# Loading and splitting layer 0's rows earlier, sharing the adapter picks with ScalarE, and reordering two updates of a two-layer kernel

## The edit

- SyncE's queue: the two rows of the bias `bb` and the rows of `r_raw` (Bmat twice, b0) come before x instead of behind it and behind two pieces of Wb.
- ACT copies half of the picked adapters of A0 and B0 (batches 4 to 7), which VectorE did alone. ACT's picks of A0, and the wait for A0, stand ahead of its four A1 loads.
- ACT makes `r1` directly behind the first half of U; Pool makes `r2` and splits the bias before the `partition_all_reduce` and no longer behind it.
- ACT copies the chosen rows of U into `r1` and splits Wb in another order; the high part of `b1` is made before x1 of t = 1.
- VectorE takes q (part 1) and the low part of Wb (part 2) later, splits `b1` before h, and makes x1 of batch 1 before it quantises t = 0.
- TensorE does `update(0, ...)` in one piece, and `update(1, ...)` inside the first half of t = 1's product. `lora_a(0)` moves back by two pieces, and the warm-up is 34 transposes, not 44.

```diff
--- before.py
+++ after.py
@@ -26,7 +26,7 @@
 NL = NM + NE
 CG = 4
 XST = 6
-WARM_UP = 44
+WARM_UP = 34
 MAGIC = 1.5 * 2.0 ** 23
 QMAX = 127.0
 TINY = 2.0 ** -126
@@ -150,7 +150,7 @@
                                                           sem("lora_zero"))
         expand_made, r1_made, r2_made = sem("expand_made"), sem("r1_made"), sem("r2_made")
         b_picked, a1_picked, a0_picked, sel_made = sem("b_picked"), sem("a1_picked"), sem("a0_picked"), sem("sel_made")
-        a1_turned = sem("a1_turned")
+        a1_turned, b_picked_act, a0_picked_act = sem("a1_turned"), sem("b_picked_act"), sem("a0_picked_act")
         bx_done, bx_read = sem("bx_done"), sem("bx_read")
         p_step, p_copied = sem("p_step"), sem("p_copied")
         lg_done, amax_ready, gmax_ready = sem("lg_done"), sem("amax_ready"), sem("gmax_ready")
@@ -240,23 +240,22 @@
             for b in range(KH):
                 adapter = sp.value_load(ids_s[0:1, NB + b:NB + b + 1], min_val=0, max_val=NA1 - 1)
                 sp.dma_start(rows_of(a1_rows, b), A1[bass.ds(adapter, 1)].rearrange("a r d -> (a r) d")).then_inc(a1_in, 16)
+            for row in (2 * RZ, 3 * RZ):
+                sp.dma_start(bb_in[row:row + 1, :], bb.rearrange("(o n) -> o n", o=1)).then_inc(bb_loaded, 16)
+            sp.wait_ge(rows_zero, 1)
+            sp.dma_start(r_raw[0:RZ, :], Bmat).then_inc(rows_in, 16)
+            sp.dma_start(r_raw[2 * RZ:3 * RZ, :], Bmat).then_inc(rows_in, 16)
+            sp.dma_start(r_raw[48:49, :], b0.rearrange("(o n) -> o n", o=1)).then_inc(rows_in, 16)
             for b in range(NB):
                 sp.dma_start(odd_piece(b), x[b, :, 1]).then_inc(xo_in[b], 16)
             sp.dma_start(xr[0][:, 0, :, :], x[0, :, 0]).then_inc(xe_in[0], 16)
             load_w0(6)
             load_w0(7)
-            sp.wait_ge(rows_zero, 1)
-            sp.dma_start(r_raw[0:RZ, :], Bmat).then_inc(rows_in, 16)
-            sp.dma_start(r_raw[2 * RZ:3 * RZ, :], Bmat).then_inc(rows_in, 16)
-            sp.dma_start(r_raw[48:49, :], b0.rearrange("(o n) -> o n", o=1)).then_inc(rows_in, 16)
             sp.dma_start(rt[:, :, :], RT).then_inc(rt_in, 16)
             sp.dma_start(kept_s[:, :], kept).then_inc(kept_in, 16)
             for i in range(2 * KH):
                 half, rows, cols = wb_part(i)
                 sp.dma_start(wb_raw[:, rows, cols], Wb[half, :, rows, :]).then_inc(wb_in[i], 16)
-                if i == 1:
-                    for row in (2 * RZ, 3 * RZ):
-                        sp.dma_start(bb_in[row:row + 1, :], bb.rearrange("(o n) -> o n", o=1)).then_inc(bb_loaded, 16)
             for b in range(NB):
                 adapter = sp.value_load(ids_s[0:1, NB + b:NB + b + 1], min_val=0, max_val=NA1 - 1)
                 sp.dma_start(rows_of(b1_raw, b), B1[bass.ds(adapter, 1)].rearrange("a r d -> (a r) d")).then_inc(b1_in, 16)
@@ -331,8 +330,6 @@
 
             nc.gpsimd.memset(lora_r[:, :].bitcast(F32), 0.0).then_inc(lora_zero, 1)
             nc.gpsimd.memset(q[:, :, :], 0.0).then_inc(q_zero, 1)
-            pool.wait_ge(amax_ready, 2)
-            nc.gpsimd.partition_all_reduce(gmax[:, :], amax[:, :], P, bass.bass_isa.ReduceOp.max).then_inc(gmax_ready, 1)
             pool.wait_ge(r1_made, 1)
             nc.gpsimd.tensor_tensor(r2[:, :], r_raw[:, :], r1[:, :].bitcast(F32), ALU.subtract).then_inc(r2_made, 1)
 
@@ -346,6 +343,8 @@
             nc.gpsimd.tensor_tensor(lora_r[3 * RZ:3 * RZ + 1, :], bb_in[3 * RZ:3 * RZ + 1, :],
                                     lora_r[3 * RZ:3 * RZ + 1, :].bitcast(F32), ALU.subtract).then_inc(bb_split, 1)
             pool.wait_ge(bb_split, 1)
+            pool.wait_ge(amax_ready, 2)
+            nc.gpsimd.partition_all_reduce(gmax[:, :], amax[:, :], P, bass.bass_isa.ReduceOp.max).then_inc(gmax_ready, 1)
 
             def low_of_x1(t, half):
                 pool.wait_ge(x1_high, split_order(t, half))
@@ -388,6 +387,11 @@
             act.wait_ge(masks, 5)
             nc.scalar.copy(first_act[:, :], ident[:, 0:1])
             act.wait_ge(ids_in, 16)
+            chosen = [act.value_load(ids_s[0:1, b:b + 1], min_val=0, max_val=NA0 - 1) for b in range(KH, NB)]
+            act.wait_ge(a0_in, 16)
+            for b in range(KH, NB):
+                last = nc.scalar.copy(a0_s[:, :, b, :], a0_raw[:, bass.ds(chosen[b - KH], 1), :, :].rearrange("p a k r -> p (a k) r"))
+            last.then_inc(a0_picked_act, 1)
             for b in range(KH, NB):
                 adapter = act.value_load(ids_s[0:1, NB + b:NB + b + 1], min_val=0, max_val=NA1 - 1)
                 act.dma_start(rows_of(a1_rows, b), A1[bass.ds(adapter, 1)].rearrange("a r d -> (a r) d")).then_inc(a1_in, 16)
@@ -474,28 +478,32 @@
                     cols = slice(half * HALF, (half + 1) * HALF)
                     nc.scalar.activation(a_bf[:, cols], quant[:, cols], ACT.Copy, bias=-MAGIC).then_inc(abf_ready, 1)
 
+            act.wait_ge(b0_in, 16)
+            for b in range(KH, NB):
+                nc.scalar.copy(bt[:, :, b, 0:RK], b0_raw[:, bass.ds(chosen[b - KH], 1), :, :].rearrange("p a k r -> p (a k) r")
+                               ).then_inc(b_picked_act, 1)
             high_of_u(0)
+            act.wait_ge(rows_in, 48)
+            nc.scalar.copy(r1[:, :], r_raw[:, :]).then_inc(r1_made, 1)
             copy_ut(0)
             for b in range(NB):
                 read_bx(b)
-            act.wait_ge(rows_in, 48)
-            nc.scalar.copy(r1[:, :], r_raw[:, :]).then_inc(r1_made, 1)
             act.wait_ge(e1_in, 1)
             nc.scalar.activation(prob[:, :, :], logit[:, :, :], ACT.Exp).then_inc(e1_out, 1)
             read_even(0)
             act.wait_ge(e2_in, 1)
             nc.scalar.activation(gate[:, :, :], gate[:, :, :], ACT.Exp, scale=-2.0).then_inc(e2_out, 1)
             high_of_u(1)
+            rows_of_r1(0)
             high_of_wb(0)
-            high_of_wb(1)
             act.wait_ge(marks_set, 2)
             act.wait_ge(wt_done, 1)
             nc.scalar.copy(wt_s[:, :], pH[0:NB * NE, 0:P]).then_inc(wt_copied, 1)
             act.wait_ge(wt_copied, 1)
             mask_weights(0)
-            rows_of_r1(0)
             copy_ut(1)
             factor_of_c(0)
+            high_of_wb(1)
             high_of_c(0)
             rows_of_r1(1)
             act.wait_ge(qu_done, 1)
@@ -503,16 +511,14 @@
             high_of_wb(2)
             high_of_x1(0, 0)
             high_of_wb(3)
-            high_of_wb(4)
             high_of_x1(0, 1)
-            high_of_wb(5)
-            high_of_wb(6)
-            high_of_wb(7)
+            for i in range(4, 2 * KH):
+                high_of_wb(i)
+            act.wait_ge(b1_in, 16 * NB)
+            nc.scalar.copy(b1[:, 0, :], b1_raw[:, :]).then_inc(b1_high, 1)
             high_of_x1(1, 0)
             high_of_x1(1, 1)
             cast_h(0)
-            act.wait_ge(b1_in, 16 * NB)
-            nc.scalar.copy(b1[:, 0, :], b1_raw[:, :]).then_inc(b1_high, 1)
             mask_weights(1)
             read_even(1)
             factor_of_c(1)
@@ -583,7 +589,7 @@
             nc.vector.tensor_copy(selu[:, 1, 96 + RK:P], ident[:, 0:RK])
             nc.vector.tensor_copy(ident_r[:, :], ident[:, :]).then_inc(selu_made, 1)
             dve.wait_ge(ids_in, 16)
-            chosen = [dve.value_load(ids_s[0:1, b:b + 1], min_val=0, max_val=NA0 - 1) for b in range(NB)]
+            chosen = [dve.value_load(ids_s[0:1, b:b + 1], min_val=0, max_val=NA0 - 1) for b in range(KH)]
 
             def low_of_u(half):
                 dve.wait_ge(u_high, half + 1)
@@ -592,11 +598,11 @@
                                         ).then_inc(u_split, 1)
 
             dve.wait_ge(a0_in, 16)
-            for b in range(NB):
+            for b in range(KH):
                 last = nc.vector.tensor_copy(a0_s[:, :, b, :], a0_raw[:, bass.ds(chosen[b], 1), :, :].rearrange("p a k r -> p (a k) r"))
             last.then_inc(a0_picked, 1)
             dve.wait_ge(b0_in, 16)
-            for b in range(NB):
+            for b in range(KH):
                 nc.vector.tensor_copy(bt[:, :, b, 0:RK], b0_raw[:, bass.ds(chosen[b], 1), :, :].rearrange("p a k r -> p (a k) r")
                                       ).then_inc(b_picked, 1)
             for part_of in range(2):
@@ -751,24 +757,24 @@
             make_c(0)
             low_of_c(0)
             low_of_wb(1)
-            take_q(1)
             make_x1(0, 0)
             make_x1(0, 1)
             low_of_first_x1(0)
-            low_of_wb(2)
             make_x1(0, 2)
             make_x1(0, 3)
+            low_of_wb(2)
             low_of_first_x1(1)
+            take_q(1)
             for i in range(3, 2 * KH):
                 low_of_wb(i)
-            low_of_h(0)
             dve.wait_ge(b1_high, 1)
             nc.vector.tensor_tensor(b1[:, 1, :], b1_raw[:, :], b1[:, 0, :].bitcast(F32), ALU.subtract).then_inc(b1_split, 1)
+            low_of_h(0)
             make_c(1)
             low_of_c(1)
-            quantise(0)
             for c in range(4):
```

(31 more changed lines are left out.)

## What the kernel has to compute

```python
# layer 0
u  = (x @ B0[ids0].T) @ A0[ids0].T             # rank 16, one of 8 adapters a batch
H  = u @ W0.T + b0                             # 1024 x 1024
z  = u @ A                                     # rank 32
lg = 0.5 * H[odd rows, :8] / max|H...| + 0.5 * (z[odd rows] @ LiMEs.T) / max|...|
g  = soft top-2 of softmax(lg)                 # one set of 8 weights for two rows
x1 = x + H + ((z * (g @ LiMEs)) @ Bmat) * 0.5
# layer 1
y  = x1 @ Wb.T + bb + (x1 @ A1[ids1].T) @ B1[ids1].T     # rank 16, one of 32 adapters
s  = max|y| of the row / 127
a  = round(y / s)                              # int8
out = x1 + (a @ W8.T) * s * weight_scale
```

## Baseline

| | us |
|---|---|
| time, median of 3 runs (342.57 to 347.83) | 343.86 |
| the profiled execution's own time | 345.61 |
| its span in the profile | 343.8 |
| PE busy, 94% of the span | 324.6 |
| PE weight load busy, 77% | 265.6 |
| DVE busy, 42% | 145.7 |
| POOL busy, 27% | 92.2 |
| ACT busy, 22% | 73.9 |

### Profiler output for the unedited kernel

How to read it: one execution, slowest core, us unless ns; L and a number is a source line. 1 busy time by engine, 2 the same in 40 slices (tenths; PEclk the granted TensorE clock), 3 DMA queues, 4 the chain that set the end, 5 groups by cost and what they waited for, 6 DMA issues and landing times.

```text
span 343.8 us, 5318 instructions
## 1 busy us (share of the span) xinstructions
PE 324.6 (94%) x2073; PEld 265.6 (77%) x2073; DVE 145.7 (42%) x330; ACT 73.9 (22%) x152; POOL 92.2 (27%) x84
## 2 busy tenths in 40 slices
PE   7889956997999999999999999999999999999994
PEld 7448655866888888888888888888888888888894
DVE  5231645765334181417141724172417241634064
ACT  1002544610412140213011301131112111211010
POOL 3000080140502052205320531153114411441135
PEclk9999986898999999999999999999999999999999
DMA  7999951156151324232423232423241313030314
GB/s 235 348 378 363 376 168 61 23 202 189 23 86 31 122 49 136 49 122 47 127 55 126 46 112 64 132 47 102 67 139 38 107 61 87 15 101 0 92 32 184
DMA packets 32112, 40.77 MB, mean 119 GB/s; under 512 B 18885, under 2 KB 19141, under 8 KB 31960
## 3 DMA queue, kind: packets, MB, share of 16 engines
q1 hardware_dynamic: 14920, 33.88, 30.0%
q10 hardware_dynamic: 17024, 4.46, 6.8%
q0 software_dynamic: 144, 2.10, 1.6%
HBM read 23.85 MB, written 8.39 MB: 94 GB/s over the span
## 4 chain that ended last, share of the span: by engine, by line
PE 79%; DVE 4%; issue 1%; ACT 1%; POOL 1%; POOLq 0%; DVEq 0%; ACTq 0%
PE pY L944 15%; PE pY L946 15%; PE pY L945 15%; PE acc L1001 14%; PE pG L922 2%; PE pG L921 2%; DVE wb_lo L696 2%; PE pY L979 2%; PE acc L944 1%; PE acc L945 1%; PE pG L816 1%; PE acc L946 1%; PE pY L955 1%; PE pT L1017 1%; PE pH L934 1%
## 5 line engine op out<-in xcount | busy, mean ns | idle before, releaser
L944 PE MATMUL pY<-wb_hi,x1h 128*128 128x512 f32 x224 | 91.2, 407 | 0.0
L946 PE MATMUL pY<-wb_hi,x1h 128*128 128x512 f32 x224 | 87.7, 392 | 0.0
L945 PE MATMUL pY<-wb_lo,x1h 128*128 128x512 f32 x224 | 87.4, 390 | 0.0
L353 POOL TENSOR_TENSOR x1h<-xr,x1h 128x512 fp32r<-128x512 f32 x30 | 39.3, 1329 | 103.9 <-ACT x1h L446 103.9
L360 POOL TENSOR_TENSOR xr<-scaled,xr 128x512 f32<-128x512 f32 x28 | 35.7, 1288 | 103.4 <-DVE scaled L744 103.4
L721 DVE TENSOR_REDUCE mag<-pY 128x1 f32<-128x512 f32 x30 | 20.6, 689 | 81.1 <-PE pY L979 81.1
L1001 PE MATMUL acc<-a_t,w_t 128*128 128x256 bf16 x448 | 51.3, 273 | 0.0
L946 PEld LDWEIGHTS pY<-wb_hi,x1h 128*128 128x128 f32 x224 | 42.0, 188 | 9.4
L944 PEld LDWEIGHTS pY<-wb_hi,x1h 128*128 128x128 f32 x224 | 42.1, 188 | 9.2
L1001 PEld LDWEIGHTS acc<-a_t,w_t 128*128 128x128 bf16 x448 | 42.7, 98 | 8.0 <-issue 3.3
L945 PEld LDWEIGHTS pY<-wb_lo,x1h 128*128 128x128 f32 x224 | 42.3, 189 | 7.2
(11 more groups left out here) (171 smaller groups left out, 325.1 us busy)
## 6 DMA issues: line engine op xcount, KB each, us to landing
xr<-in_x_dram SPq DMA_DIRECT2D x16, 512.0 KB, 4.0
out_dram<-xr SPq DMA_DIRECT2D x15, 512.0 KB, 3.1
w_t<-in_W_dram SPq DMA_DIRECT2D x8, 512.0 KB, 10.2
wb_raw<-in_Wb_dram SPq DMA_DIRECT2D x8, 512.0 KB, 12.8
xst<-in_x_dram SPq DMA_DIRECT2D x6, 512.0 KB, 12.0
w_t<-in_W_dram POOLq DMA_DIRECT2D x1, 2048.0 KB, 8.7
lora_r<-b SPq DMA_DIRECT2D x24, 64.0 KB, 2.5
r<-ub SPq DMA_DIRECT2D x21, 64.0 KB, 2.3
```

The lines of the kernel that those rows point to most:

```text
L353: nc.gpsimd.tensor_tensor(x1h[:, t % 3, ks, 1, :], xr[(t // 2) % 3][:, t % 2, ks, :], x1h[:, t % 3, ks, 0, :].bitcast(F32), ALU.subtract). ...
L944: nc.tensor.matmul(y_bank(t, half)[:, :], hi, wb_hi[:, k, cols], start=(k == 0), stop=False)
L945: nc.tensor.matmul(y_bank(t, half)[:, :], hi, wb_lo[:, k, cols], start=False, stop=False)
L946: nc.tensor.matmul(y_bank(t, half)[:, :], lo, wb_hi[:, k, cols], start=False, stop=False)
```

## Expected

The prediction took TensorE's opening stretch, before about 90 us, as the bound. It summed 5.5 + 3 + 3.5 - 2 = 10 us off 343.9 and forecast 334 us, range 329 to 341 us.

## Measured

| | before | after |
|---|---|---|
| time, median | 345.25 us (342.57 to 347.83, 4 runs) | 333.8 us (333.07 to 334.12, 4 runs) |
| span of the profiled execution | 343.8 us | 331.3 us |
| mean granted clock in it | 0.978 | 0.992 |

What follows compares the result with a forecast made beforehand.

Steps and rivals of the forecast that it cites:

- The bound: From about 90 us on TensorE hardly idles, so the end moves only by what the opening stretch loses.
- The main cause: Opening: Pool subtracts r 7.33 us after its reduction, holding up ACT's copies; earlier, layer 1 starts near 51.5, gaining about 5.5 us.
- The clock: Matmuls behind the opening's waits should run at the full clock more often, worth some 3 us.
- The two moved updates: One-piece update lets Wb's splits run ahead, moved update fills the 2.06 us wait at 81.32: 3 to 4 us.
- The head, the step that failed: ACT's four A1 loads issued only near 10.5 us, behind the picks, while TensorE already waited for these rows: 2 us charged.
- The other side: Pool pays a 7.33 us switch between amax and gate, delaying the opening 7 us: about 346 us (within 2%: chance 0.20).

## Review

### Why the prediction was right

**The bound.** It held that only the opening stretch could move, since TensorE runs nearly without idle time from about 90 us on. From the start of t = 2's product (93.55 us before, 81.01 after) to the end the kernel took 250.25 us before and 250.29 after. All of the gain lies ahead of that. Below, the head is what lies ahead of `mixing(0)` (44.45 us before, 45.38 after), and the middle what lies between that and t = 2's product (49.10 before, 35.63 after).

**The main cause: Pool's order around its reduction.** The prediction read in the profile that the subtraction for `r2` began 7.33 us behind the reduction over partitions, and that ACT's copies of r and of u_t, and TensorE behind them, waited for it. With Pool's order (and with it the place of one copy on ACT) undone in the changed kernel, TensorE's 3.62 us wait and the half clock behind it came back and the kernel took 338.96 us instead of 333.8; with this part and the early rows alone in the old kernel it took 340.07 us instead of 345.74. So 5.2 to 5.7 of the 11.45 us are this part, and in the middle some 3.6 of it are the wait and 1.7 the product behind it (3.78 us instead of 2.05). The early rows are its condition: in the old kernel ACT could make r1 only at 35.88 us, when the rows had landed, and in the new one at 19.83. They weren't run without Pool's new order. But that the data came early isn't enough: with r1 made at 20.9 us but the subtraction behind the reduction, it began at 45.43 us, 7.78 us after the reduction's end. The predicted starts were near 45 us for the q product, 47 for c and 51.5 for layer 1's first matmuls; measured were 45.80, 48.02 and 51.86. Predicted gain at that point 5.5 us, measured 57.01 - 51.86 = 5.15. VectorE's part of the split of c was also faster without Pool beside it, as foreseen. Before, and after:

```profile
49.76 1.83 DVE L676 TENSOR_TENSOR c<-c_raw,c 48x256 fp32r<-48x256 f32 x1 [0.47 <-ACT c L418]
...
47.54 0.42 DVE L682 TENSOR_TENSOR c<-c_raw,c 48x256 fp32r<-48x256 f32 x1 [0.75 <-ACT c L422]
```

In the other kernels the same instruction took 1.56 and 1.84 us where Pool was splitting the bias during it, and 0.42 where it was not.

The Trainium skill, "GPSIMD Engine Reference", section "2.1 Instruction dispatch", says that the first call of a freshly loaded kernel pays about 6 us more for loading code, with no instruction of it in the profile. The gaps here, 7.33 and 7.78 us with nothing recorded, look alike and are somewhat longer. That code is loaded in them isn't shown by any run here.

**The clock.** The prediction gave 3 us for matmuls that would run at the full clock. The mean granted clock rose from 0.978 to 0.992. Stretch by stretch, the clock stood at half for some 13.6 us before, 1.5 of them idle, and for 3.4 us after, 0.3 of them idle; as an estimate from that, matmuls gave back (12.1 - 3.1) / 2 = 4.5 us. In the old kernel with transposes put into its waits, the waits stayed, the clock stayed up, and it took 343.01 us instead of 345.74. So the term is real and its size, 2.7 to 4.5 us, lies about the predicted one; a part of what the clock gives is lost again in waits for VectorE (1.05 us for c and 0.61 for the low part of Wb in the filled kernel).

The Trainium skill, "TensorE: Matmul & The Clock Gate", section "What's actually happening", knows two states, 1.2 and 2.4 GHz, set by how busy the engine has been. The trace agrees: behind the 3.62 and 3.34 us waits of the old kernel the granted clock was 0.50, and a product of 16 matmuls took 3.68 us instead of 2.05.

**The two moved updates.** The prediction gave 3.5 us for the earlier splits of Wb and the filled 2.06 us wait together. With the first update in two pieces again the middle was 2.1 us longer, and the kernel took 336.71 us; with the second update back behind the bias product it was 4.0 us longer, and the kernel took 338.98 us. Together that is some 6 us, more than the 3.5; but it holds the half clock too, which the prediction counted apart. Moving the second update gives more than the wait it covers, because without it TensorE waits 2.88 us for the B1 rows (which land 8.35 us after their split) and then runs at half the clock. Pool's part and the two updates, undone one by one, add up to 13.3 us by the medians and to 11.0 us in the middle, beside the 13.5 us by which it became shorter in all. The 2.5 us left are the other reorderings and what the parts do to each other; these weren't separated.

**The head, the step that failed.** The prediction charged 2 us, because ACT's four A1 loads would be issued only near 10.5 us, behind the picks, so that the rows for which TensorE already waited would land later. They were issued from 5.59 us on, and the rows landed earlier, not later: at 18.85 us instead of 19.53. The head became 0.93 us longer for another reason. TensorE starts U at 7.81 us instead of 11.16, so its wait for the A1 rows grows from 1.24 to 3.91 us, and behind it the clock is at half until 22.0 us. From the landing of the rows to the product behind the four matmuls with W0 it takes 4.26 us instead of 2.74. That is -0.68 + 1.52 us, nearly all of the 0.93.

With ACT's loads put back in front of its picks, U starts at 10.55 us and the rows land at 19.33, so their issue on ACT doesn't set the landing. But the wait is 1.67 us, the clock stays up, TensorE is through this stretch 1.04 us earlier, and the kernel took 331.96 us instead of 333.8. So the order on ACT does cost something like the charge (1.8 us by the medians, which the ratios don't resolve), by the clock behind a longer wait and not by late rows. SyncE's four A1 loads, issued from 6.96 to 11.46 us behind eight loads of 512 KB and one of 168 KB, are what is left as the cause of the landing: with ACT's loads in front SyncE's were issued 0.44 us later, and the rows came 0.48 us later. Moving them wasn't tried.

The earlier start of U comes from sharing the picks. VectorE's picks before, the U matmuls behind them, and VectorE's picks after:

```profile
9.56 1.04 DVE L596 COPY a_s<-a_raw 128x128 f32 x7 [3.19 <-issue]
...
11.16 7.13 PE L846 MATMUL pY<-w_t,a_s 128*128 128x512 f32 x16 [1.34 <-DVE a_s L596]
...
7.12 0.64 DVE L602 COPY a_s<-a_raw 128x128 f32 x4 [0.75 <-issue]
```

A0 lands 3.3 to 3.8 us after its issue at 1.15, near 4.5 to 5 us, in the old kernel too. There VectorE's picks began only at 9.56 us, behind 3.19 us in which its row shows nothing; with four adapter numbers to read instead of eight they begin at 7.12, behind 0.75 us. That fits some 0.6 us for each number read into a register, and so does ACT, which in the kernel with the A1 loads first stood for 2.27 us ahead of its picks with four such reads. So the start gained more by the fewer reads (2.44 us) than by the fewer copies (1.3 us for all eight). No run has the shared picks alone.

**The other side.** The prediction's rival had Pool pay the same 7 us ahead of the reduction once vector work came first, for 346 us. The reduction began 0.24 us after its input was ready (0.14 us before), so nothing was lost there, and the time of 346 us failed. But Pool had been idle for 8.94 us ahead of it: a price of 7 us could have been paid unseen, and this run doesn't tell whether there is one.

**The sum.** Predicted and measured: start of layer 1 5.5 (5.15 with the head's loss already in it, 6.08 without), clock and updates 6.5 (7.39 from there to t = 2's product), head -2 (-0.93). The first two are not cleanly parted: the first update now stands in one piece ahead of layer 1's first product, some 1.9 us of work and waiting that lay behind its first eight matmuls before. The prediction said 10 us; the medians say 11.45, the spans of the two profiled executions 12.5. A head that was charged too much and updates that were credited too little err on the same side, within the range. That the time itself, 333.8 us, is so near to the predicted 334 is luck: the kernel before measured 345.25 us beside it, not the 343.9 from which the prediction counted.

### What to carry to other kernels

Look at what an engine does behind a special instruction: work that others wait for goes ahead of it, and such an idle stretch may fall where nobody needs the engine. A short wait of TensorE in a dense stretch costs its own length and can cost slower matmuls behind it (it did behind 3.62, 3.34 and 2.06 us in the old kernel, and did not behind waits of 2.12 and 1.67 us in two variants of the new one), so fill it with work that has to be done anyway, as the second update does here. An earlier start is worth nothing if the next thing on the path comes when it came before; here U started 3.35 us earlier, the A1 rows came only 0.68 us earlier, and the longer wait brought the clock down.

### What was not expected of the hardware

The clock also fell where TensorE had not waited. In the old kernel with filled waits, the row of TensorE is full from 26 to 36 us and the granted clock is 0.50 from 31 to 34 us. Columns: stretch, length, busy time (instructions) of PE, PEld, DVE, ACT, POOL, then clock, DMA share and GB/s.

```profile
29.00:30.00 1.00, 1.00 (x13) 0.94 (x16) 0.00 (x0) 0.01 (x1) 0.00 (x0) 1.00 1.06 422
30.00:31.00 1.00, 1.00 (x32) 0.79 (x33) 0.95 (x3) 0.27 (x1) 0.00 (x0) 0.79 1.02 406
31.00:32.00 1.00, 1.00 (x26) 0.99 (x24) 0.00 (x0) 0.27 (x1) 0.00 (x0) 0.50 1.06 393
```

Small matmuls run there: the expansion (40x48) and the projections (128x32 by 128). The 96 matmuls of the odd projections took 4.50 us instead of 3.31. The same program part ran at 1.00 in the profiled executions of the kernels before and after, and at 0.50 in that of the kernel with the A1 loads first (4.73 us). In the old kernel with the early rows and Pool's order alone, the clock fell to 0.50 at 45 us, in the product for q, with no idle piece of more than 0.32 us in the 5 us ahead of it; the changed kernel had two such pieces there and kept the clock. Nothing in the edits accounts for these falls. That they come and go between executions of one and the same kernel is likely but not shown, since each kernel has one trace. They cost 1.2 to 1.6 us each, and explain a part of the differences in the head that no edit made; the landing of the A1 rows (18.68 to 20.05 us in kernels with the same loads) explains another.
